# Nine of 36 index masks on GpSimd, new orders and PSUM banks, on eight cores

## The edit

The masks `mask.c.1` (c = 0 to 8) go from VectorE's list to GpSimd's. GpSimd loads index chunks 6, 7 and 8 between its masks. The 40 warm matmuls at the start go; four come in after `exp1.0.1`, one before `turnx3.0.0` and one at the very end. The orders and banks of all lists but SP's are new; the three `keys` steps of ScalarE, which read the context, move back, and the step `y` of VectorE, which overwrites the context, now waits for them.

```diff
     "pe": """
-        warm.0.0@0 warm.1.0@0 ... warm.20.0@0 val0.0.0@0 mrow.0.0@1 projk.0.0@2
-        val0.1.0@0 projq.0.0@3 projk.1.0@1 warm.21.0@4 ... warm.33.0@0 projq.1.0@0 selq0.0.0@3 selq0.0.1@2 warm.34.0@1 ...
-        warm.39.0@1 selk0.0.0@1 selk0.0.1@2 selq0.1.0@3 selq0.1.1@1 lut.0.0@0 lut.0.1 max0.0.0@4 max0.0.1@6 max0.0.2@2 lut.0.2 lut.0.3
+        mrow.0.0@6 projk.0.0@7 projk.1.0@1 projq.0.0@6 projq.1.0@1 selk0.0.0@2 val0.0.0@6 selq0.0.0@4 selk0.1.0@7 max0.0.0@2 max0.0.1@4 val0.1.0@0
+        selq0.1.0@1 selq0.1.1@7 selq0.0.1@6 selk0.1.1@2 selk0.0.1@3 turn0.0.0@4 max0.0.2@0 lut.0.0@7 lut.0.1 exp0.0.0@4 max0.0.3@0 max0.0.4@2 lut.0.2
...
+        down0.1.7 exp1.0.0@6 max1.0.3@2 exp1.0.1@0 warm.8.0@4 warm.54.0@4 warm.23.0@4 warm.15.0@2 turn1.0.1@3 max1.1.0@4 max1.1.1@6 exp1.0.2@2
...
+        pv1.1.1 warm.38.0@4 turnx3.0.0@0 up1.0.0@7 up1.0.1@5 up1.0.2@3 up1.0.3@6 up1.0.4@4 down1.0.0@1 down1.0.1 turnx3.1.0@3 down1.0.2 up1.0.5@0
...
+        down1.1.5 warm.61.0@1""",
     "act": """
-        ... place.2.0 keys.0.0 keys.0.1 exp0.0.4 ... take0.0.0 take0.0.1 keys.0.2 ...
+        ... exp0.0.7 keys.0.0 zeros.0.2 take0.0.0 take0.0.1 mask.5.3 ... gelu.0.0 keys.0.1 gelu.0.1 place.7.0 ... gelu.0.7 keys.0.2 takex1.1.0 ...
     "dve": """
-        qrest.1.0 mask.0.0 mask.0.1 maskany.0.0 mask.0.2 mask.1.0 mask.1.1 max0.0.0 max0.0.1 max0.0.2 add0.0.0 mask.1.2 mask.2.0 mask.2.1 max0.0.3
+        qrest.1.0 max0.0.0 max0.0.1 mask.0.0 mask.0.2 add0.0.0 max0.0.2 mask.1.0 max0.0.3 max0.0.4 mask.1.2 add0.0.1 max0.0.5 mask.2.0 max0.1.0
...
     "pool": """
-        clear.0.0 ident.0.0 ones.0.0 swap.0.0 idx.0.0 widen.0.0 pow.0.0 pow.1.0 idx.1.0 idx.2.0 idx.3.0 idx.4.0 idx.5.0 idx.6.0 idx.7.0 idx.8.0
-        widen.0.1 join0.0.0 pow.0.1 bias.0.0 join0.1.0 pow.1.1 pow.0.2 bias.1.0 pow.1.2 join1.0.0 pow.0.3 pow.1.3""",
+        ident.0.0 clear.0.0 idx.0.0 pow.0.0 pow.1.0 idx.1.0 ones.0.0 idx.2.0 swap.0.0 idx.3.0 idx.4.0 idx.5.0 mask.0.1 mask.1.1 widen.0.0 mask.2.1
+        mask.3.1 idx.6.0 mask.4.1 idx.7.0 mask.5.1 idx.8.0 mask.6.1 join0.0.0 mask.7.1 pow.0.1 mask.8.1 join0.1.0 bias.0.0 pow.1.1 pow.0.2 bias.1.0
+        pow.1.2 widen.0.1 join1.0.0 pow.0.3 pow.1.3""",
...
-MASKS = {engine: [(c, k) for name, c, k in program(engine) if name == "mask"] for engine in ("dve", "act")}
+MASKS = {engine: [(c, k) for name, c, k in program(engine) if name == "mask"] for engine in ("dve", "act", "pool")}
...
                     dve.wait_ge(bias_kept, b + 1)
+                    dve.wait_ge(keys_ready, 3)
...
+                elif name == "mask":
+                    to, index = index_mask_tiles(pool, b, k)
+                    nc.gpsimd.tensor_scalar(to, index, entry[:, k:k + 1], None, ALU.is_equal).then_inc(index_masks_ready["pool"], 1)
```

More of the change, by code:

```diff
@@ L127 @@
     "pe": """
[L128 to L143, removed]
@@ L144 @@
-        down1.0.1 down1.0.2 up1.1.0@1 down1.0.3 down1.0.4 up1.1.1@3 down1.1.0@1 up1.1.2@2 up1.1.3@3 down1.1.1 down1.1.2 up1.1.4@2 up1.1.5@3 down1.1.3
-        down1.0.5 down1.1.4 down1.1.5""",
-    "act": """
[L147 to L153, removed]
@@ new lines @@
+        mrow.0.0@6 projk.0.0@7 projk.1.0@1 projq.0.0@6 projq.1.0@1 selk0.0.0@2 val0.0.0@6 selq0.0.0@4 selk0.1.0@7 max0.0.0@2 max0.0.1@4 val0.1.0@0
+        selq0.1.0@1 selq0.1.1@7 selq0.0.1@6 selk0.1.1@2 selk0.0.1@3 turn0.0.0@4 max0.0.2@0 lut.0.0@7 lut.0.1 exp0.0.0@4 max0.0.3@0 max0.0.4@2 lut.0.2
+        lut.0.3 lut.1.0@0 turn0.0.1@1 exp0.0.1@4 max0.1.0@2 max0.0.5@6 lut.1.1 lut.1.2 exp0.0.2@6 max0.0.6@4 lut.1.3 lut.2.0@2 turn0.0.2@1 max0.0.7@6
+        exp0.0.3@4 lut.2.1 lut.2.2 lut.2.3 max0.1.1@0 exp0.0.4@6 pv0.0.0@4 lut.3.0@5 exp0.0.5@6 max0.1.2@2 turn0.0.3@0 lut.3.1 lut.3.2 exp0.0.6@2
@@ new lines @@
+        max0.1.3@0 lut.3.3 pv0.0.1 exp0.0.7@2 max0.1.4@0 max0.1.5@6 pv0.0.2 lut.4.0@5 lut.4.1 lut.4.2 pv0.0.3 lut.4.3 turn0.1.0@6 max0.1.6@0 lut.5.0@2
+        lut.5.1 lut.5.2 lut.5.3 exp0.1.0@6 max0.1.7@4 turn0.1.1@3 den0.0.0@0 turn0.1.2@2 lut.6.0@1 exp0.1.1@4 exp0.1.2@2 exp0.1.3@6 lut.6.1 lut.6.2
+        lut.6.3 exp0.1.4@2 exp0.1.5@4 turn0.1.3@0 pv0.1.0@6 lut.7.0@3 pv0.1.1 lut.7.1 exp0.1.6@0 exp0.1.7@4 turnx1.0.0@2 rank.0.0@7 pv0.1.2 lut.7.2
+        lut.7.3 pv0.1.3 up0.0.0@0 up0.0.1 up0.0.2 up0.0.3 den0.1.0@1 up0.0.4@4 up0.0.5 lut.8.0@2 lut.8.1 lut.8.2 lut.8.3 up0.0.6 up0.0.7 down0.0.0@7
@@ new lines @@
+        down0.0.1 down0.0.2 down0.0.3 down0.0.4 down0.0.5 turnx1.1.0@3 down0.0.6 down0.0.7 rank.1.0@3 up0.1.0@0 up0.1.1 up0.1.2 up0.1.3 up0.1.4@4
+        up0.1.5 down0.1.0@5 up0.1.6 down0.1.1 max1.0.0@6 max1.0.1@2 max1.0.2@0 up0.1.7 down0.1.2 down0.1.3 down0.1.4 down0.1.5 turn1.0.0@4 down0.1.6
+        down0.1.7 exp1.0.0@6 max1.0.3@2 exp1.0.1@0 warm.8.0@4 warm.54.0@4 warm.23.0@4 warm.15.0@2 turn1.0.1@3 max1.1.0@4 max1.1.1@6 exp1.0.2@2
+        exp1.0.3@0 max1.1.2@4 max1.1.3@2 turn1.1.0@7 pv1.0.0@0 pv1.0.1 exp1.1.0@4 exp1.1.1@6 turn1.1.1@1 den1.0.0@0 exp1.1.2@2 exp1.1.3@4 pv1.1.0@1
@@ new lines @@
+        pv1.1.1 warm.38.0@4 turnx3.0.0@0 up1.0.0@7 up1.0.1@5 up1.0.2@3 up1.0.3@6 up1.0.4@4 down1.0.0@1 down1.0.1 turnx3.1.0@3 down1.0.2 up1.0.5@0
+        down1.0.3 up1.1.0@7 up1.1.1@4 up1.1.2@5 down1.0.4 up1.1.3@6 up1.1.4@7 down1.1.0@5 down1.1.1 down1.1.2 up1.1.5@3 down1.1.3 down1.0.5 down1.1.4
+        down1.1.5 warm.61.0@1""",
+    "act": """
+        zeros.0.0 ctx.0.0 first.0.0 ctx.1.0 zeros.0.1 gates.0.0 mtake.0.0 khigh.0.0 khigh.1.0 qhigh.0.0 qhigh.1.0 evk0.0.0 evq0.0.0 value0.0.0
+        evk0.1.0 value0.1.0 evq0.1.1 evq0.1.0 evq0.0.1 evk0.0.1 evk0.1.1 mask.0.3 exp0.0.0 place.0.0 mask.1.3 exp0.0.1 exp0.0.2 place.1.0 mask.2.3
+        exp0.0.3 place.2.0 exp0.0.4 mask.3.3 exp0.0.5 exp0.0.6 place.3.0 mask.4.3 exp0.0.7 keys.0.0 zeros.0.2 take0.0.0 take0.0.1 mask.5.3 place.4.0
+        place.5.0 exp0.1.0 mask.6.3 exp0.1.1 exp0.1.2 exp0.1.3 exp0.1.4 place.6.0 exp0.1.5 mask.7.3 exp0.1.6 exp0.1.7 takex1.0.0 take0.1.0 take0.1.1
+        mask.8.3 gelu.0.0 keys.0.1 gelu.0.1 place.7.0 gelu.0.2 gelu.0.3 gelu.0.4 gelu.0.5 gelu.0.6 gelu.0.7 keys.0.2 takex1.1.0 gelu.1.0 gelu.1.1
+        gelu.1.2 gelu.1.3 place.8.0 gelu.1.4 gelu.1.5 gelu.1.6 gelu.1.7 exp1.0.0 exp1.0.1 exp1.0.2 exp1.0.3 take1.0.0 take1.0.1 exp1.1.0 exp1.1.1
+        exp1.1.2 exp1.1.3 takex3.0.0 tanh.0.0 tanh.0.1 tanh.0.2 tanh.0.3 tanh.0.4 takex3.1.0 tanh.0.5 tanh.1.0 tanh.1.1 tanh.1.2 tanh.1.3 tanh.1.4
@@ L154 @@
         tanh.1.5""",
     "dve": """
-        blank.0.0 cols.0.0 place.0.0 stats.0.0 stats.1.0 scale.0.0 table.0.0 scale.1.0 qrest.0.0 ktake.0.0 ktake.1.0 maskrows.0.0 krest.0.0 krest.1.0
-        qrest.1.0 mask.0.0 mask.0.1 maskany.0.0 mask.0.2 mask.1.0 mask.1.1 max0.0.0 max0.0.1 max0.0.2 add0.0.0 mask.1.2 mask.2.0 mask.2.1 max0.0.3
-        max0.0.4 add0.0.1 max0.0.5 max0.0.6 max0.0.7 mask.2.2 mask.3.0 mask.3.1 max0.1.0 mask.3.2 add0.0.2 add0.0.3 max0.1.1 mask.4.0 mask.4.1
-        max0.1.2 mask.4.2 max0.1.3 mask.5.0 max0.1.4 add0.1.0 max0.1.5 mask.5.1 add0.1.1 mask.5.2 mask.6.0 mask.6.1 add0.1.2 max0.1.6 max0.1.7
@@ L160 @@
[L160 to L163, removed]
@@ L164 @@
-        silu.1.5 last.0.0 last.1.0""",
+        blank.0.0 cols.0.0 stats.0.0 place.0.0 scale.0.0 stats.1.0 maskrows.0.0 ktake.0.0 ktake.1.0 scale.1.0 krest.0.0 krest.1.0 qrest.0.0 table.0.0
+        qrest.1.0 max0.0.0 max0.0.1 mask.0.0 mask.0.2 add0.0.0 max0.0.2 mask.1.0 max0.0.3 max0.0.4 mask.1.2 add0.0.1 max0.0.5 mask.2.0 max0.1.0
+        max0.0.6 mask.2.2 add0.0.2 max0.0.7 mask.3.0 mask.3.2 max0.1.1 max0.1.2 add0.0.3 maskany.0.0 max0.1.3 mask.4.0 mask.4.2 max0.1.4 mask.5.0
+        max0.1.5 mask.5.2 add0.1.0 max0.1.6 mask.6.0 max0.1.7 add0.1.1 add0.1.2 mask.6.2 mask.7.0 divide0.0.0 divide0.0.1 stats.0.1 mask.7.2 add0.1.3
@@ new lines @@
+        scale.0.1 router.0.0 router.0.1 mask.8.0 mask.8.2 divide0.1.0 divide0.1.1 stats.1.1 scale.1.1 router.1.0 y.0.0 stats.0.2 scale.0.2 router.1.1
+        max1.0.0 max1.0.1 max1.0.2 add1.0.0 y.1.0 stats.1.2 max1.0.3 scale.1.2 add1.0.1 max1.1.0 max1.1.1 max1.1.2 add1.1.0 max1.1.3 add1.1.1
+        divide1.0.0 divide1.0.1 stats.0.3 scale.0.3 divide1.1.0 divide1.1.1 stats.1.3 silu.0.0 silu.0.1 silu.0.2 silu.0.3 scale.1.3 silu.0.4 silu.0.5
+        silu.1.0 silu.1.1 silu.1.2 silu.1.3 silu.1.4 silu.1.5 last.0.0 last.1.0""",
@@ L205 @@
             _last[_one] = _use
-MASKS = {engine: [(c, k) for name, c, k in program(engine) if name == "mask"] for engine in ("dve", "act")}
+MASKS = {engine: [(c, k) for name, c, k in program(engine) if name == "mask"] for engine in ("dve", "act", "pool")}
 def mask_engine(c, k):
-    return "dve" if (c, k) in MASKS["dve"] else "act"
+    return next(engine for engine, made in MASKS.items() if (c, k) in made)
 def masks_made(engine, c, k=LG - 1):
```

## The computation

```python
x = x + tanh(g_xattn[0]) * xattn0(layernorm(x), ctx, mask)   # 16 heads of 8, projections, mask
x = x + tanh(g_ffn[0])  * ffn0(layernorm(x))                 # top 64 of 128 rows by a router, 256 -> 1024 -> 256, gelu
x = x + tanh(g_xattn[1]) * xattn1(layernorm(x), ctx)         # 8 heads of 16, no projections
x = x + tanh(g_ffn[1])  * ffn1(layernorm(x))                 # silu(x @ lut[gate_idx].T) * (x @ lut[up_idx].T),
                                                             # then @ lut[down_idx].T; 256 -> 688 -> 256
```

## The kernel as it stood

| | |
|---|---|
| time, median of 2 runs | 126.41 us (125.75 to 127.07) |
| the profiled execution: its own time | 123.83 us |
| its span, slowest core (core 2, mean granted clock 0.965) | 121.9 us |
| the spans of the other seven cores (granted clock 0.993 to 1.000) | 119.3 to 120.6 us |
| busy: TensorE, VectorE, ScalarE, GpSimd | 113.9, 87.8, 76.3, 19.6 us |
| masks on VectorE, on ScalarE | 27 in 17.7 us, 9 in 16.6 us |
| chain that ended last: TensorE, VectorE, ScalarE, "issue" | 76%, 9%, 6%, 6% |

### One profiled run, no edit

One profiled execution on the slowest core, in us unless ns is written; L12 is line 12 of the kernel. 1 busy time (PEld: TensorE's weight loads), 2 busy tenths in 40 slices (PEclk: granted clock), 3 DMA queues, 4 the chain that ended last, 5 costly groups with the idle time before them and its releaser, 6 DMA issues.

```text
span 121.9 us, 3201 instructions; the slowest of 8 cores (119.3 to 121.9 us)
## 1 busy us (share of the span) xinstructions
PE 113.9 (93%) x1260; PEld 78.7 (65%) x1260; DVE 87.8 (72%) x180; ACT 76.3 (63%) x123; POOL 19.6 (16%) x47
## 2 busy tenths in 40 slices
PE   5979999998999999998999989997999998999991
PEld 4748945565546545634469969875864744999960
DVE  5959999999997699999515784588863575840231
ACT  2983997597899988898979413706231692541220
POOL 7599000000000005003032105001000210100000
PEclk9999999999999999999999999999657999999997
DMA  3699999999999950000000000000000000000002
GB/s 91 169 138 120 133 152 160 149 158 165 181 260 265 305 194 0 5 0 0 5 5 0 0 3 0 0 0 5 0 0 0 0 5 0 0 5 0 0 0 86
DMA packets 4255, 8.42 MB, mean 69 GB/s; under 512 B 657, under 2 KB 2577, under 8 KB 4242
## 3 DMA queue, kind: packets, MB, share of 16 engines
q0 software_dynamic: 1296, 4.26, 24.0%
q1 hardware_dynamic: 2514, 3.50, 9.3%
q10 hardware_dynamic: 432, 0.46, 1.2%
HBM read 12.22 MB, written 0.26 MB: 102 GB/s over the span
## 4 chain that ended last, share of the span: by engine, by line
PE 76%; DVE 9%; ACT 6%; issue 6%; ACTq 1%; DVEq 0%
PE psum L461 72%; DVE masks L917 3%; PE psum L555 2%; DVE mxw L926 2%; ACT P L756 2%; ACT V L704 1%; DVE recip L949 1%; ACT L704 1%; ACT mxw L704 1%; ACTq L438 1%; DVE QT L931 1%; PE psum L616 0%; PE psum L645 0%; DVE ctx L998 0%; DVE att L962 0%
## 5 line engine op out<-in xcount | busy, mean ns | idle before, releaser
L926 DVE TENSOR_REDUCE mxw<-psum 128x4 f32<-128x1024 f32 x24 | 28.5, 1218 | 5.5 <-PE psum L461 5.5
L756 ACT ACTIVATE P<-psum 128x1024 f32<-128x1024 f32 x24 | 23.5, 1027 | 9.4 <-PE psum L461 9.4
L461 PE MATMUL psum<-masks,table 128*32 128x512 bf16 (+2 forms) x432 | 24.2, 360 | 1.0 <-DVE masks L917 0.9
L917 DVE TENSOR_SCALAR masks<-idx,tables 128x2048 bf16<-128x2048 bf16 (+2 forms) x27 | 17.7, 695 | 0.5 <-PE psum L461 0.5
L739 ACT ACTIVATE masks<-idx,ramp 128x2048 bf16<-128x2048 bf16 (+2 forms) x9 | 16.6, 1846 | 1.9 <-PE psum L461 1.8
L461 PEld LDWEIGHTS psum<-masks,table 128*32 128x32 bf16 x432 | 10.4, 96 | 10.8 <-issue 3.0
L461 PE MATMUL psum<-P,V 128*32 128x256 f32 x192 | 13.4, 403 | 0.4 <-ACT P L756 0.4
L949 DVE RECIPROCAL recip<-psum 128x256 f32<-128x256 f32 x4 | 7.0, 1753 | 5.2 <-PE psum L461 5.2
L1026 POOL TENSOR_TENSOR rstd<-rstd,mhalf 128x1 f32<-128x1 f32 x8 | 4.9, 620 | 32.6 <-DVE rstd L812 32.6
L461 PEld LDWEIGHTS psum<-P,V 128*32 128x32 f32 x192 | 5.7, 115 | 5.6 <-issue 1.4
L791 ACT ACTIVATE th<-psum 128x128 f32<-128x128 f32 (+1 forms) x12 | 3.3, 276 | 8.7 <-PE psum L461 8.0
(11 more groups left out here) (146 smaller groups left out, 189.5 us busy)
## 6 DMA issues: line engine op xcount, KB each, us to landing
idx<-in_indices POOLq DMA_DIRECT2D x6, 512.0 KB, 14.4
w<-in_L_ffn_w SPq DMA_DIRECT2D x2, 1024.0 KB, 13.7
idx<-in_indices POOLq DMA_DIRECT2D x2, 352.0 KB, 14.2
V<-in_v SPq DMA_DIRECT2D x1, 512.0 KB, 15.9
idx<-in_indices POOLq DMA_DIRECT2D x1, 384.0 KB, 26.8
later<-in_later SPq DMA_DIRECT2D x1, 324.5 KB, 9.1
ctx<-in_ctx ACTq DMA_DIRECT2D x2, 128.0 KB, 3.8
xin<-in_x SPq DMA_DIRECT2D x2, 128.0 KB, 3.0
```

The lines of the kernel that those rows point to most:

```text
L461: return nc.tensor.matmul(o, l, r, start=start, stop=stop, skip_group_check=True)
L756: nc.scalar.activation(to, score_banks(name, b, k).rearrange("p j n -> p (j n)"), ACT.Exp, scale=L.scale).then_inc(probs_ready[i][b], 1)
L917: nc.vector.tensor_scalar(to, index, entry[:, k:k + 1], None, ALU.is_equal).then_inc(index_masks_ready["dve"], 1)
L926: nc.vector.tensor_reduce(to, score_banks(name, b, k).rearrange("p j (s t) -> p j s t", s=HALVES), AX.X, ALU.max, negate=True).then_inc(ma ...
```

## On the chip

Run time went up by 23.6%.

The changed kernel takes 155.1 us (median of 11 runs, 153.53 to 159.75), the kernel before 126.0 us (median of 10 runs in all). The ratio is 1.236, 95% interval 1.226 to 1.246: it is slower by 29 us. The ratios and intervals here leave out the slower executions, in which some cores show a lowered clock, the medians do not, so a ratio can differ from that of its two medians. The profiled execution took 155.2 us, its slowest core is core 7 with a span of 153.5 us.

The account below looks back on a forecast made before the run. It took TensorE as nearly without pause from about 15 to 60 us, VectorE and ScalarE close behind. From 126.4 us it took 1.4 (pause and order), 1.3 (clock) and 0.3 (start): 123.4 us, between 120.3 and 127.5.

Parts of the forecast that it names:

- the overlap: From 15 to 60 us GpSimd, with hardly any work, takes nine masks from VectorE; the freer VectorE helps by about 1.4 us.
- I estimate 2 to 3.5 us for each: Each GpSimd mask, reading one two-byte operand, takes 2 to 3.5 us, below the 5.8 us of eight 256-column operations.
- every look-up of a chunk waits for its second mask ... about 131 us: GpSimd masks over 5 us each delay look-ups, norm and join: about 131 us; slower by over 2% had 0.14.
- About 6 us: Nine masks leaving VectorE, about 6 us, mostly off the path; pause before TensorE's look-ups and freer order give 1.4 us.
- The clock, 1.3 us: From 80 to 100 us, four warm matmuls among the second layer's scores recover 1.3 us, the distance to the next core.
- the start with its order, 0.3 us: At the start, dropped warm matmuls free nothing and may slow first matmuls; earlier first scores; together 0.3 us gain.

## Review

### Why the prediction was wrong

The prediction said 123.4 us, between 120.3 and 127.5; measured are 155.1 us, a ratio of 1.236. "First reciprocal" below is the VectorE instruction with which the division of the first batch's attention begins, at 50.75 us in the kernel before; the masks are made ahead of it for the most part.

- **The main cause, absent from the prediction: VectorE stands still while GpSimd makes a mask.** With nine unused GpSimd masks added to the kernel before, for which no look-up waits, it took 165.9 us beside 126.3. With six such masks, of 29.7 us in sum, it took 153.9 us, and all of the loss lay ahead of the first reciprocal, where they run. In the changed kernel single VectorE masks take 5.3 instead of 0.75 us and end 0.4 to 0.5 us behind GpSimd's; in sum 34.8 us are lost so on masks, norm and small steps, beside a span longer by 31.6 us. The failed step is the overlap: the prediction took GpSimd's masks to run beside VectorE's work at no cost to it, and never asked what the two engines share. The Trainium skill, SBUF — State Buffer, section "Who interferes with whom", says that GpSimd and VectorE's two-port fast modes contend for one pair of SBUF ports, and that whoever comes second waits for the whole instruction of the first. The trace agrees for VectorE's masks, one cast and the norm's scaling: they end 0.03 to 0.54 us after GpSimd's mask, and with GpSimd's masks cut into 256 columns no VectorE mask took over 1.06 us. Steps with two SBUF operands were let in some 1.5 us before GpSimd's mask ended (below).
- **"I estimate 2 to 3.5 us for each" GpSimd mask: mis-sized.** A mask of 2,048 columns takes 5.44 us, the nine take 44.8 us. The row in hand, 0.726 us for 256 columns, times eight gives 5.8 us, 7% too long; the discount for one operand of two bytes had no row behind it. The Trainium skill, GPSIMD Engine Reference, section "4.1 Engine selection", calls GpSimd roughly line-rate for one input, in its row on add, multiply and maximum. This mask, a comparison in bfloat16, ran at 2.65 ns a column, where VectorE takes 0.36 for the same mask and 1.2 for a row maximum of 1,024 float32 columns from PSUM; so the measurement decides against it here.
- **The rival, "every look-up of a chunk waits for its second mask ... about 131 us": right in size of a mask, wrong in mechanism and price.** Look-ups waited 3.3 us for GpSimd. Only with each mask cut into instructions of 256 columns, 1.0 us for each of 66, did they wait 18.9 us, in a kernel of 148.5 us. That the first attention's sum and the norm would come late behind GpSimd's last masks held where nine unused masks were cut so (149.8 us): VectorE waited 12.49 and 3.58 us for them.
- **"About 6 us" off VectorE, worth 1.4: reversed.** VectorE's busy time rose from 87.8 to 116.5 us.
- **The clock, 1.3 us, and the start with its order, 0.3 us: they gave nothing that can be measured.** With the nine masks put back on VectorE, the new orders, banks and warm matmuls kept, the kernel took 124.5 us beside 126.3 in the median, and the ratio was 1.007 (0.999 to 1.015). The granted clock from 80 to 100 us was indeed 1.00 there instead of 0.81 and 0.85 on the profiled core, which is what was forecast (the other seven cores had 1.00 there before too), but look-ups started 4.5 us later than before, which was not: the gain behind the first reciprocal (3.7 us) and the loss ahead of it (4.8 us) cancel. That the warm matmuls set among the second layer's scores are what kept the clock was not tried alone.

How much of the 29 us is the lowered clock and how much the waits themselves, no run parted. The clock was 0.66 to 0.77 in three windows of 10 us in which TensorE waits for VectorE, and 0.71 in one behind them (mean 0.889 on the slowest core, 0.965 before), and TensorE's look-ups were busy for 31.8 us instead of 24.2. A working GpSimd is not by itself what lowers it: with the unused masks cut into pieces it was busy for 9.83 of the 10 us from 40 to 50 at a clock of 1.00, and the clock was 0.71 from 58 to 70, where TensorE was busy for 1.04 of 12 us. That the lowered clock follows from the standstill, by way of TensorE's waits, is inferred from this.

### What to carry to other kernels

Before work goes to an idle engine, price it by a row of that engine per column, and ask what it shares with the busy one: an idle GpSimd was not a free one, since VectorE's own masks could not run during one of its masks, up to 5.4 us each time. In a trace, look for instructions whose greatest duration is far above their median and which end with another engine's: they wait while they count as busy, which neither a busy share nor a list of waits shows. Cutting the long instruction into short ones removes the standstill and brings a start cost for each piece, so it helps only where the sum still fits (69 us of pieces instead of 46 did not).

### What the hardware showed that was not expected

- Some of VectorE's instructions that read SBUF were let in before GpSimd's mask ended; masks, casts and the norm's scaling were not. A sum over 4 columns that began at 12.31 us ended at 16.43, and the cast behind it, started at 16.46, ended at 18.16, with the mask (12.65 to 18.13). A product over 256 columns ended at 81.66 us under a mask that ran to 83.11. Both have two SBUF operands and came through 1.7 and 1.45 us before the mask's end. The two products behind it (81.69 and 82.22 us) took their usual 0.48 us under the same mask, and so did the norm's statistics over 256 columns their 0.43, which have one operand:

```profile
12.31 4.12 DVE L901 TENSOR_TENSOR rest<-rest,pieces 128x4 f32<-128x4 f32 x1
16.46 1.70 DVE L903 CAST pieces<-rest 128x4 bf16<-128x4 f32 x1
...
78.13 3.53 DVE L951 TENSOR_TENSOR att<-att,recip 128x256 f32<-128x256 f32 x1
...
82.74 0.43 DVE L805 BATCH_NORM_STATS2 stat<-x 128x6 f32<-128x256 f32 x1
```

- GpSimd is hardly slowed in turn in the changed kernel, where its mask of 2,048 columns took 5.43 to 5.61 us. It can be: among the nine unused masks one took 6.44 us, started between the beginnings of two VectorE masks (22.12 and 22.78 us, 0.74 us each):

```profile
22.30 6.44 POOL L1069 TENSOR_SCALAR Q<-Q,tables 128x2048 bf16<-128x2048 bf16 x1 [2.29 <-PE psum L465]
```

- A comparison on GpSimd costs 5.44 us for 2,048 columns, 3.84 for 1,408 and 0.60 for 128: some 2.5 ns a column and 0.3 us of start, an estimate worked out from these three. As instructions of 256 columns a piece had a mean of 1.01 and 1.08 us in the two kernels that used them.
